# Gate products placed among the last key tiles, cell deltas placed right behind the query products

## The edit

The 16 key tiles go round seven banks (0 to 6) instead of eight, and start in bank 5; so a tile waits for the bank of the tile seven before it. Bank 7 is then free in the opening. The gate products are cut in four parts, one ahead of each of the last four key tiles (12 to 15); the part ahead of tile 15 also holds the product with `Bm` and the turn of the expert weights. They all go into bank 7, columns 256 to 455. ScalarE copies them out between the last squares and the last two tiles' scaling, where they were copied behind the queries' squares. The cell deltas stand right behind the second query product, ahead of the first query turn, both halves in bank 7, columns 0 to 255, and no longer wait for the last key tile's release; the wait for it now stands ahead of the keys' turn.

```diff
+            def gates(ks):
+                for k in ks:
+                    for x in range(2):
+                        col = HD * (4 * (k // 2) + 2 * x + k % 2)
+                        chunks(ps[HD * x:HD * (x + 1), 7, 256 + k * NE:256 + (k + 1) * NE], lambda o: raw_wo[:, o, col:col + HD],
+                               lambda o: gate0[:, o, :])
+                    chunks(ps[:, 7, 320 + k * NE:320 + (k + 1) * NE], lambda o: raw_w1[:, o, k * P:(k + 1) * P],
+                           lambda o: gate1[:, o, :])
...
             for t in range(NT):
                 if t % 4 == 0:
                     pe.wait_ge(S4["x_in"][t // 4], 16)
-                wait(pe, S["kv_nr"], t - 7)
-                chunks(ps[:, t % 8, :], lambda k: xt[...], lambda k: wkv[:, k, :]).then_inc(S["kv_mm"], 1)
+                if t == 12:
+                    pe.wait_ge(S["raw_dma"], 16 * 5)
+                if t >= 12:
+                    gates((t - 12,))
+                if t == 15:
+                    chunks(ps[:, 7, 384:384 + NE], lambda o: raw_b[:, o, :], lambda o: gate1[:, o, :])
+                    pe.wait_ge(S["eaw_ok"], 1)
+                    pe.transpose(ps[:, 7, 448:448 + NE], eaw, ident[0:NE, 0:NE]).then_inc(S["pre_w"], 1)
+                wait(pe, S["kv_nr"], t - 6)
+                chunks(ps[:, (t - 2) % 7, :], lambda k: xt[...], lambda k: wkv[:, k, :]).then_inc(S["kv_mm"], 1)
...
             opening = uses(-1)
             pe.wait_ge(S["w_q"], 16)
-            pe.wait_ge(S["kv_nr"], NT - 7)
+            pe.wait_ge(S["kv_nr"], NT - 6)
             project_q(opening, 0)
-            pe.wait_ge(S["kv_nr"], NT - 5)
+            pe.wait_ge(S["kv_nr"], NT - 4)
             queries(1, 2).then_inc(S["o_p1"], 1)
-            pe.wait_ge(S["raw_dma"], 16 * 5)
-            for k in range(KC):
...
-            pe.transpose(ps[:, 1, 192:192 + NE], eaw, ident[0:NE, 0:NE]).then_inc(S["pre_w"], 1)
+            cell_deltas(range(ST)).then_inc(S["delta"], 1)
             pe.wait_ge(bc, 1)
             turn_q(0, 0)
-            cell_deltas()
+            pe.wait_ge(S["kv_nr"], NT)
             pe.wait_ge(S2["kvd"][0], 64)
             for p in range(2):
                 turn_k(p, 0, 3 + p)
```

On ScalarE and VectorE the reads follow the new places:

```diff
                 for t in (2 * n + 2, 2 * n + 3):
                     if t < NT:
                         squares(t)
+                if 2 * n + 2 == NT:
+                    ac.wait_ge(S["pre_w"], 1)
...
                 for t in (2 * n, 2 * n + 1):
                     scaled(t)
...
-                    TT(wgt[half, :, 0:NE], ps[half, 6 + x, 0:ST * NE]..., imp[half], ALU.mult)
+                    TT(wgt[half, :, 0:NE], ps[half, 7, 0:ST * NE]..., imp[half], ALU.mult)
```

More of the change, by code:

```diff
@@ L778, in _, with cell_deltas @@
             pe.wait_ge(S["w_kv"], 16)
+            def gates(ks):
[6 more added lines that the diff above has]
+                           lambda o: gate1[:, o, :])
+            at_v = atoms.rearrange("a (p t) -> a t p", t=ST)
+            def cell_deltas(ts):
+                pe.wait_ge(S["pre_c"], 1)
+                pe.wait_ge(S["atoms_d"], 32)
+                for t in ts:
+                    for y in range(2):
+                        m = pe.matmul(ps[64 * y:64 * y + 64, 7, t * NE:(t + 1) * NE], at_v[64 * y:64 * y + 64, t, :],
+                                      eaw_t[64 * y:64 * y + 64, :], start=True, stop=True)
+                return m
             for t in range(NT):
@@ L781, in _ @@
                     pe.wait_ge(S4["x_in"][t // 4], 16)
-                wait(pe, S["kv_nr"], t - 7)
-                chunks(ps[:, t % 8, :], lambda k: xt[t // 4 % 3][:, k, t % 4 * P:(t % 4 + 1) * P], lambda k: wkv[:, k, :]).then_inc(S["kv_mm"], 1)
+                if t == 12:
[7 more added lines that the diff above has]
+                wait(pe, S["kv_nr"], t - 6)
+                chunks(ps[:, (t - 2) % 7, :], lambda k: xt[t // 4 % 3][:, k, t % 4 * P:(t % 4 + 1) * P], lambda k: wkv[:, k, :]).then_inc(S["kv_mm"], 1)
             bk, bc = S["bk"], S["bc"]
@@ L846, in project @@
                 half(x, 0).then_inc(bk, 1)
[L848 to L859, removed]
             def cell_sums(at, x):
@@ L1132, in squares @@
                 for h in range(NG):
-                    c = ac.activation(sq[t % 4][:, h * HD:(h + 1) * HD], ps[:, t % 8, h * HD:(h + 1) * HD], ACT.Square, accum_out=ss[:, t % 4, h:h + 1])
+                    c = ac.activation(sq[t % 4][:, h * HD:(h + 1) * HD], ps[:, (t - 2) % 7, h * HD:(h + 1) * HD], ACT.Square, accum_out=ss[:, t % 4, h:h + 1])
                 c.then_inc(S["kv_sq"], 1)
@@ L1140, in scaled @@
                 for h in range(NG):
-                    ac.activation(nrm[t % 2][:, h * HD:(h + 1) * HD], ps[:, t % 8, h * HD:(h + 1) * HD], ACT.Copy, scale=rstd[:, t % 4, h:h + 1])
+                    ac.activation(nrm[t % 2][:, h * HD:(h + 1) * HD], ps[:, (t - 2) % 7, h * HD:(h + 1) * HD], ACT.Copy, scale=rstd[:, t % 4, h:h + 1])
                 wait(ac, S4["p1k"][t % 4], 16 * (t // 4))
-                ac.activation(kv_out[t % 4][:, KD:D], ps[:, t % 8, KD:D], ACT.Copy).then_inc(S["kv_nr"], 1)
+                ac.activation(kv_out[t % 4][:, KD:D], ps[:, (t - 2) % 7, KD:D], ACT.Copy).then_inc(S["kv_nr"], 1)
             for t in range(2):
@@ L1150, in _ @@
                         squares(t)
+                if 2 * n + 2 == NT:
+                    ac.wait_ge(S["pre_w"], 1)
+                    ac.activation(w_o[:, :, D:DG], ps[:, 7, 256:256 + KC * NE], ACT.Copy)
+                    ac.activation(w1_g[:].rearrange("p a b -> p (a b)"), ps[:, 7, 320:320 + KC * NE], ACT.Copy)
+                    ac.activation(eaw_t[:], ps[:, 7, 448:448 + NE], ACT.Copy)
+                    ac.activation(lora_b[:, D:DG], ps[:, 7, 384:384 + NE], ACT.Copy).then_inc(S["pre_c"], 1)
                 for t in (2 * n, 2 * n + 1):
@@ L1257, in _ @@
             squares_of(1, 2)
[L1258 to L1262, removed]
             q_out(0, 0, 0)
@@ L1638, in cell_weights @@
                     half = slice(64 * x, 64 * x + 64)
-                    TT(wgt[half, :, 0:NE], ps[half, 6 + x, 0:ST * NE].rearrange("p (t e) -> p t e", e=NE), imp[half], ALU.mult)
+                    TT(wgt[half, :, 0:NE], ps[half, 7, 0:ST * NE].rearrange("p (t e) -> p t e", e=NE), imp[half], ALU.mult)
                 ve.drain().then_inc(S["wgt_ok"], 1)
```

## What the kernel has to compute

```python
# layer 0, cond: attention of 8 query heads over 4 key heads, with new keys put into a paged pool
q = x @ Wq.T ; k = x @ Wk.T ; v = x @ Wv.T
q = rope(rms(q)) ; k = rope(rms(k))
k_all, v_all = gather(pool with k and v written in)
o = softmax(q @ k_all.T * SCALE, window of 256) @ v_all
y = o @ Wo.T
# layer 0, ffn: experts given by cells (mask_idx) of a 512 x 512 matrix
logits = clip(y @ gate_w.T, -50, 50) ; top 2, softmax
deltas = softmax(expert_atom_weights) @ atoms          # 8 x 4096
weighted = deltas * sigmoid(importance)
out = y @ W.T + scatter(weighted of the chosen experts)
# layer 1, cond: linear with a low-rank adapter; ffn: 8 experts, gelu
h = x @ W.T + scal * (x @ A.T) @ Bm.T
probs = softmax(h @ gate_w) ; top 2 ; fc1, gelu, fc2
```

## Where the time went without the edit

| what | value |
|---|---|
| median of 3 runs | 1002.11 us (1000.24 to 1002.25) |
| the profiled execution: own time, span | 1000.02 us, 998.2 us |
| TensorE busy | 939.3 us (94%) |
| VectorE, ScalarE, GpSimd busy | 564.5, 399.9, 363.8 us |
| mean granted TensorE clock, whole run | 0.967 |
| granted clock 60 to 72.5 / 72.5 to 84.4 / 84.4 to 92.5 / 92.5 to 105 us | 1.00 / 0.66 / 0.50 / 0.50 |
| TensorE's share of the chain that ended last | 54% |

### One profiled run, no edit

The page is one execution under the profiler, slowest core; times in us unless marked ns, Lnnn a source line. Parts: engine busy times, 40 slices in busy tenths (PEclk is TensorE's granted clock), DMA queues, the critical chain, the costliest instruction groups (busy, mean ns, idle before and its releaser), DMA issues.

```text
span 998.2 us, 18621 instructions
## 1 busy us (share of the span) xinstructions
PE 939.3 (94%) x4720; PEld 614.0 (62%) x4721; DVE 564.5 (57%) x2456; ACT 399.9 (40%) x1256; POOL 363.8 (36%) x475
## 2 busy tenths in 40 slices
PE   8999899998888978899999999999999999999997
PEld 3448465555554545554444448888767767767774
DVE  5777758887769888755333433456733333333332
ACT  3644357656655545421111112223524334334432
POOL 3576115666775252133333330334311211211212
PEclk9995799999999989999999999999999999999999
DMA  7863934254337354069988737994744544544421
GB/s 263 261 258 108 362 106 115 58 150 99 121 74 258 118 203 161 35 170 237 199 203 209 190 78 266 355 330 165 230 96 105 122 89 105 124 91 102 105 74 33
DMA packets 82069, 160.39 MB, mean 161 GB/s; under 512 B 17480, under 2 KB 22744, under 8 KB 80465
## 3 DMA queue, kind: packets, MB, share of 16 engines
q1 hardware_dynamic: 45712, 95.39, 28.7%
q0 software_dynamic: 24832, 42.71, 20.5%
q10 hardware_dynamic: 11456, 21.51, 6.6%
HBM read 102.17 MB, written 69.00 MB: 171 GB/s over the span
## 4 chain that ended last, share of the span: by engine, by line
PE 54%; DMA 17%; DVE 10%; issue 8%; POOL 6%; DVEq 3%; SPq 1%; ACTq 1%; ACT 1%; POOLq 0%
PE ps L760 45%; DMA acc<-R,tok_i 8%; DMA m_buf<-tot,cell_i 6%; PE ps L766 3%; DVE R L338 2%; POOL m_buf L666 2%; DMA R<-acc 1%; DVE R L1702 1%; PE ps L834 1%; DMA R<-rows 1%; POOL R L628 1%; POOL R L652 1%; PE ps L772 1%; PE ps L815 1%; PE ps L857 1%
## 5 line engine op out<-in xcount | busy, mean ns | idle before, releaser
L760 PE MATMUL ps<-R 128*128 128x128 f32 (+4 forms) x2768 | 679.2, 401 | 20.5 <-DVE R L1582 9.1
L760 PEld LDWEIGHTS ps<-R 128*128 128x128 f32 x2768 | 416.3, 192 | 231.7 <-issue 212.6
L730 POOL DMA_INDIRECT out_x<-R,tok_i x39 | 60.7, 1555 | 227.7 <-DVEq L2160 149.6
L1364 ACT ACTIVATE R<-ps,inv_f 128x128 f32<-128x128 f32 x156 | 44.6, 369 | 174.7 <-PE ps L760 174.6
L658 POOL DMA_INDIRECT rows<-R,slot_i x64 | 65.5, 1024 | 131.1 <-DVEq L1792 62.9
L730 POOL DMA_INDIRECT acc<-R,tok_i x39 | 60.6, 1555 | 103.3 <-DVE R L2064 102.0
L1691 DVE CUSTOM_DVE_ANT_0 R<-ps,R,q_scale 128x384 f32<-128x384 f32 x128 | 76.0, 613 | 14.0 <-issue 13.9
L1180 ACT ACTIVATE R<-R,nmx 128x384 f32<-128x384 f32 x128 | 78.1, 615 | 14.1 <-DVE nmx L1691 11.8
L2155 DVE TENSOR_TENSOR R<-ps,R 128x512 f32<-128x512 f32 x39 | 27.0, 692 | 87.4 <-PE ps L760 87.3
L1356 ACT ACTIVATE R<-R 128x2048 f32 x39 | 74.6, 1913 | 2.1 <-issue 2.0
L766 PEld LDWEIGHTS ps<-ident,R 128*128 128x128 f32 x440 | 53.3, 144 | 35.4 <-issue 23.7
(11 more groups left out here) (325 smaller groups left out, 964.4 us busy)
## 6 DMA issues: line engine op xcount, KB each, us to landing
R<-rows SPq DMA_DIRECT2D x78, 258.0 KB, 3.3
R<-in_b SPq DMA_DIRECT2D x39, 256.0 KB, 3.5
m_buf<-R SPq DMA_DIRECT2D x8, 1024.0 KB, 13.1
R<-m_buf SPq DMA_DIRECT2D x16, 512.0 KB, 5.0
R<-in_fc ACTq DMA_DIRECT2D x16, 512.0 KB, 4.6
R<-acc SPq DMA_DIRECT2D x32, 256.0 KB, 5.6
R<-in_fc ACTq DMA_DIRECT2D x8, 1024.0 KB, 11.1
R<-in_x_t SPq DMA_DIRECT2D x4, 1024.0 KB, 9.2
```

The costliest lines, as they stand in the source:

```text
L730: po.indirect_dma_start(out=sums[s], out_offset=bass.IndirectOffsetOnAxis(ap=tok_i[:, s:s + 1], axis=0), in_=rows[s], in_offset=None, boun ...
L760: m = pe.matmul(out, lhs(k), rhs(k), start=(k == 0 and first), stop=(k == KC - 1 and last))
```

## Measured

Change in run time: +0.87%.

| | before | with the change |
|---|---|---|
| median | 1002.95 us (7 runs) | 1013.24 us (7 runs, 1009.63 to 1015.20) |
| ratio to before | 1 | 1.0087 (95% interval 1.006 to 1.0114) |
| the profiled execution: own time, span | 1000.02, 998.2 us | 1015.20, 1013.4 us |
| TensorE busy | 939.3 us | 939.0 us |

The kernel is 0.9% slower, about 9 us. The runs of before scatter from 1000.24 to 1011.31 us, so the ratio is a better measure than the difference of two single runs. In the two traces TensorE did the same work in the same busy time: what was added to the span is time in which it waited.

A forecast was written before the change was run, and what follows sets the result against it. The prediction took TensorE, then a long tail behind the last key tile, to bound the kernel; 7.3 us of gates less waits of 0.51 and 1.04 gave 1002.1 + 5.7 = 1007.8 us, range 1003.5 to 1013.5.

The forecast's parts named there:

- The gates ran in the shadow of the tail and cost it nothing; ahead of the last tile they delay it: Gate products, 72.50 to 84.25 us, cost the tail nothing; put ahead of the last key tile, they delay it 7.3 us.
- The gates' own time is 7.3 us at full clock: Gate products ahead of the last key tile: 104 records at 0.07 us cost 7.3 us at clock 1.00.
- The clock stays at 1.00 between the wide tiles: TensorE's granted clock, expected to stay at 1.00 for gate products between full-width key tiles; before, it fell to 0.50.
- A fall of the clock among the last key tiles: Rival at the last key tiles: they take twice as long, time near 1016 us; no separate chance given.
- VectorE's waits for the deltas and the first scores, 0.51 and 1.04 us, go: Ahead of VectorE's first maximum: waits of 0.51 us for cell deltas and 1.04 us for first scores both vanish.
- The sum, 5.7 us: Shift of VectorE's first maximum: 7.3 - 0.51 - 1.04 = 5.7 us, added to 1002.1 us.
- Nothing downstream has slack: Behind VectorE's first maximum: later batches, cell scatters and routing all follow it, so its 5.7 us shift reaches the end.

## Afterwards

### Why the prediction was right, and where its terms were off

The main cause of the loss is the gates' place. The last key tile's squares open a tail of squares, roots, scaling, rotary turn, store, gather and first scores that takes 31 us and on which everything later hangs. With the gate products ahead of that tile the squares began at 76.20 us instead of 65.74, VectorE's first maximum at 106.34 instead of 97.08, and the kernel took 1.0087 of its time (interval 1.0060 to 1.0114). With the gate products alone put back behind the queries, and all else of the change kept, the squares began at 66.86 us, the first maximum came at 97.45 us, and the ratio was 0.9974 (0.9945 to 1.0003).

Point by point:

- *The gates ran in the shadow of the tail and cost it nothing; ahead of the last tile they delay it.* Right for the most part. In the profile before, the tail doesn't wait for TensorE from 66 us on until its very end, and nearly all of the 11.75 us of gate products lay beside it for free. But not all: behind the gates TensorE came late with the deltas and the first scores, and VectorE waited 0.51 and 1.04 us for them. The chain of work that ended last in that profile runs through TensorE, gate products and deltas included:

```profile
19.79 64.46 PE ps L760 x227
84.45 1.04 PE ps L766 x4
85.50 7.17 PE ps L857 x128
```

  So TensorE and the tail were within 1.6 us of each other, which bounds what taking the gates away from there could win. With the gates computed twice ahead of the tiles, the first maximum came 22.2 us later than before and the kernel took 1.0219 of its time (1.0150 to 1.0289).
- *The gates' own time is 7.3 us at full clock.* Too small. The small products alone run at 0.07 us a record, but each passage between them and a wide tile costs more: a part with its tile took 5.35 us, a tile alone 3.43, so three parts cost 3 x 1.92 us. The last, longest one took 2.86 us from its start to the tile's (67.91 to 70.77), and its tile has the same 0.18 us of edge as the others (3.61 against 3.43), so it cost 3.04 us: together 8.8 us.
- *The clock stays at 1.00 between the wide tiles.* This step failed. It held over tiles 12 to 14, but behind the longest part the granted clock fell to half in tile 15 (windows of 0.52 and 0.67). From the tile's start to its squares it took 5.43 us, where tile 14 took 3.71: 1.7 us. With that last part moved behind tile 15 the clock stayed at 1.00 and the squares began at 71.46 us, 4.7 us earlier, which is the part and the clock together; the kernel took 1.0039 of before's time. A fall of the clock among the last key tiles had been named as the rival, but over all of them and with a time near 1016 us; only a part of it came. With the parts cut into 13 groups and woven between the tiles' products the clock stayed at 1.00 too, but the squares began at 76.62 us: the more frequent passages cost what the clock gave back.
- *VectorE's waits for the deltas and the first scores, 0.51 and 1.04 us, go.* They went, but 0.50 us of a wait for GpSimd's scales of the queries appeared in the same place, a path that the prediction did not look at. The relief was 10.46 - 9.26 = 1.20 us and not 1.55. Of it 0.75 us came with the deltas' new place and bank alone: with the gates put back behind the queries the first maximum stood 30.59 us behind the last squares, against 31.34 before and 30.14 with the whole change.
- *The sum, 5.7 us.* It should have been 9.3: 10.46 us of shift (8.8 for the gates and 1.7 for the clock) less 1.20. The way was right, the size was not: the missed terms are 1.5 us for the gates, 1.7 us for the clock and 0.35 us of relief. That the median of 1013.24 us still lies in the range of 1003.5 to 1013.5 us is partly luck, as it lies 0.3 us below its upper end.
- *Nothing downstream has slack.* Right. The query product that TensorE starts once VectorE has read the first cell sums came at 129.44 us instead of 120.11 (9.3 us later), the first cell scatter at 167.75 instead of 158.34 (9.4), and the ratio is worth 8.7 us.

The pair of profiled executions differs by 15.2 us, more than the ratio. Of the rest, 5.8 us arise between the first and the last of the 32 cell scatters, each of which waits for the one before it to land. From first to last they took 137.1 us in the trace of before and 143.0 with the change, but 139.7 with the gates put back, 140.3 with three parts ahead, 140.7 woven and 136.3 with the gates twice. The stretch differs by up to 6.7 us between these six traces and does not follow the gates; so a single pair of traces must not be read for the size of an effect of 9 us. As each kernel has one trace, it is likely, but not shown, that the stretch varies in the same way between executions of one kernel.

Of the clock the traces show that it falls while TensorE is busy without a gap: from 64.0 us to the fall at about 72 us the windows have 100% busy time, and the stretch from 67.91 to 70.68 us is made of 32 records only 8 columns wide. The Trainium skill, "TensorE: Matmul & The Clock Gate", section "What's actually happening", names two states, 1.2 and 2.4 GHz, and puts the lower one down to idleness. The two levels agree with the traces (0.50 and 1.00 in windows of the kernel before). Idleness is not to be seen here: the clock fell while the engine's records left no gap, so a full busy share in the profile doesn't promise the full clock. What makes it fall stays open: the same longest part, moved behind tile 15, ran without a fall, and with the parts doubled the clock fell over tile 12 but not over tile 13.

Up to the gather the tail was as long as before, 16.8 us from the last squares, as none of its parts there was touched. One of them stands out: with the change, GpSimd's root steps took 0.20 to 0.44 us each until 81.19 us and then 1.01, 0.87, 0.82 and 0.77 us while VectorE compared two operands from 81.14 to 84.96 us. The Trainium skill, "GPSIMD Engine Reference", section "1. Specifications", says that GpSimd shares its SBUF interfaces with VectorE and contends with its instructions that have two SBUF inputs; the times in this trace agree with it. The pattern is the same in the trace before, where the step at 70.73 us took 1.01 us, so it adds nothing to the difference up to the gather.

### What to carry to other kernels

Work on an engine costs nothing while what the end waits for runs on another. Before moving it, find the product whose completion starts the longest tail and keep everything that the tail doesn't need behind that product, however narrow the work is. Here, closing TensorE's later wait by filling its earlier, gapless stretch made the stretch longer by 10.5 us and won 1.2. And price small products among wide ones by a tile with its part against a tile alone (here 1.92 us for 24 records), not by the record (24 x 0.07 = 1.7 us), and allow for the clock, which took another 1.7 us here.

### What the runs showed of the hardware

- With the change, the granted clock fell to half behind 2.77 us of 8-column products that followed on three shorter parts (1.88 us each) with a key tile between them, with no idle time of TensorE in the records; it did not fall behind the shorter parts, nor when the longest part stood behind the last key tile. With each part computed twice (3.7 us) it fell over tile 12 (0.69 over the tile), not over tile 13 (1.00), and again over tile 14 (0.68), the doubled longest part (0.70) and tile 15 (0.71).
- It came back within tile 15: 0.52, 0.67, then 1.00 over three windows of about 2 us. In the kernel before, the clock fell in the gate products, at about 76.5 us, and was still 0.50 in the window from 105 to 106 us and 0.76 from 106 to 108 us; the first 512-column products behind the gates had started at 104.11 us.
- A group of eight records of 8 columns costs 0.64 us in a part of three groups and 0.81 us when each group stands alone between wide products, at full clock in both, averaged over groups of 64 and 128 weight columns.
